# Reading the attention sums out of PSUM with two whole-bank copies

## The edit

`av_out` copies each bank whole, as fp32, into `avs[s]`, which lies in tiles 12 to 15 of `fused` (unused until the feed-forward stage), and raises `avfree` after each copy. The denominators are then copied from `avs` into `den`, from one half of the partitions to the other. GpSimd multiplies the numerators from `avs` by the reciprocals in two halves of 64 partitions. The factor 1 - w, which was applied to the numerators, is now applied to V when ScalarE copies it out of PSUM. The other lines are waits that go with it.

```diff
@@ -180,7 +180,6 @@
         et = sbt("et", [128, 10, 512], BF16)
         sigma = sbt("sigma", [128, 4, 512], BF16)
         sqb = sbt("sqb", [128, 2, 512], BF16)
-        num = sbt("num", [128, 512], BF16)
         den = sbt("den", [128, 512], F32)
         rm = sbt("rm", [128, 512], F32)
         tm = sbt("tm", [128, 2, 512], F32)
@@ -209,6 +208,8 @@
         lnst = [et[:, 4 * s:4 * s + 4, :].rearrange("p a t -> p (a t)") for s in range(2)]
         th = et[:, 8:10, :].rearrange("p a t -> p (a t)").bitcast(F32)
         ga = sqb[:, 0, :]
+        avs = [fused[:, 12 + 2 * s:14 + 2 * s, :].rearrange("p a t -> p (a t)").bitcast(F32) for s in range(2)]
         sig32 = sigma[:].rearrange("p a t -> p (a t)").bitcast(F32)
         nmean = sig32[:, 0:512]
         rstd = sig32[:, 512:1024]
@@ -359,6 +360,7 @@
             v.memset(epsc[:], EPS)
             v.memset(v_tm[:, :, :, 64:128], 1.0).then_inc(S["vinit"], 1)
             v.wait_ge(S["wcol"], 1)
             v.tensor_scalar(out=wcol[:, 1:2], in0=wcol[:, 0:1], scalar1=-1.0, scalar2=1.0,
                             op0=ALU.mult, op1=ALU.add).then_inc(S["csu"], 1)
 
@@ -472,6 +474,8 @@
                 elif kind == "u":
                     b, qt, it = key[1:]
                     v.wait_ge(S["ffree"], gi)
+                    if (b, qt, it) == (0, 0, 12):
+                        v.wait_ge(S["pt"], 64)
                     v.scalar_tensor_tensor(out=fused[:, it, :], in0=bank,
                                            scalar=su_s[:, 16 * qt + it:16 * qt + it + 1], in1=ga,
                                            op0=ALU.mult, op1=ALU.mult).then_inc(S["fuse"], 1)
@@ -486,19 +490,17 @@
             def av_out(P):
 
                 if P > 0:
-                    v.wait_ge(S["pt"], P)
-                v.wait_ge(S["av"], 32 * P + 31)
-                v.tensor_scalar(out=num[0:64, :], in0=avb[0][0:64, :], scalar1=wcol[0:64, 1:2], scalar2=None,
-                                op0=ALU.mult).then_inc(S["num"], 1)
-                v.tensor_copy(den[0:64, :], avb[0][64:128, :]).then_inc(S["avfree"], 1)
-                v.wait_ge(S["av"], 32 * P + 32)
-                v.tensor_scalar(out=num[64:128, :], in0=avb[1][64:128, :], scalar1=wcol[64:128, 1:2], scalar2=None,
-                                op0=ALU.mult).then_inc(S["num"], 1)
-                v.tensor_copy(den[64:128, :], avb[1][0:64, :]).then_inc(S["avfree"], 1)
+                    v.wait_ge(S["pt"], 2 * P)
+                for s in range(2):
+                    v.wait_ge(S["av"], 32 * P + 31 + s)
+                    v.tensor_copy(avs[s], avb[s][:]).then_inc(S["avfree"], 1)
+                v.wait_ge(S["avfree"], 2 * P + 2)
+                v.tensor_copy(den[0:64, :], avs[0][64:128, :]).then_inc(S["num"], 1)
+                v.tensor_copy(den[64:128, :], avs[1][0:64, :]).then_inc(S["num"], 1)
 
             def den_part(P, c):
                 if c == 0:
-                    v.wait_ge(S["avfree"], 2 * P + 2)
+                    v.wait_ge(S["num"], 2 * P + 2)
                 v.reciprocal(den[:, c * 128:(c + 1) * 128], den[:, c * 128:(c + 1) * 128]).then_inc(S["rcp"], 1)
 
             def elu_min(m, i4):
@@ -604,9 +606,11 @@
                 gi = KVI[key]
                 a.wait_ge(S["kv"], gi + 1)
                 if key[0] == "v":
+                    if key[1] == 0:
+                        a.wait_ge(S["csu"], 1)
                     a.activation(v_ev[:, key[1], :, 0:3:2, :],
                                  sbank[gi % 4][:].rearrange("p (a c d) -> p a c d", c=2, d=64),
-                                 AF.Copy).then_inc(S["kvfree"], 1)
+                                 AF.Copy, scale=wcol[:, 1:2]).then_inc(S["kvfree"], 1)
                 else:
                     a.activation(k_fm[:, key[2], key[1] * 512:(key[1] + 1) * 512], sbank[gi % 4][:],
                                  AF.Copy).then_inc(S["kvfree"], 1)
@@ -681,7 +685,7 @@
                 b, c = divmod(P, 16)
                 if c == 0:
                     g.wait_ge(S["x1a" if b == 0 else "x1b"], 16)
-                g.wait_ge(S["num"], 2 * P + 2)
+                g.wait_ge(S["avfree"], 2 * P + 2)
                 g.wait_ge(S["rcp"], 4 * P + 4)
                 g.wait_ge(S["pool"], n_own[0])
 
@@ -691,8 +695,11 @@
                     g.wait_ge(S["padd"], 4 * n_mem)
                 if n_mom:
                     g.wait_ge(S["stat"], 4 * n_mom)
-                g.tensor_tensor(pt[:], num[:], den[:], ALU.mult).then_inc(S["pt"], 1)
-                g.wait_ge(S["pt"], P + 1)
+                g.wait_ge(S["accz"], 2 if P >= 23 else 1)
+                g.tensor_tensor(pt[0:64, :], avs[0][0:64, :], den[0:64, :], ALU.mult).then_inc(S["pt"], 1)
+                g.wait_ge(S["pt"], 2 * P + 1)
+                g.tensor_tensor(pt[64:128, :], avs[1][64:128, :], den[64:128, :], ALU.mult).then_inc(S["pt"], 1)
+                g.wait_ge(S["pt"], 2 * P + 2)
                 own(g.tensor_tensor(x1s[b][:, c, :], x1s[b][:, c, :], pt[:], ALU.add))
 
             def mem_sum(m):
```

## The computation

```python
# x: [4, 2048, 2048]; 32 query heads in 4 groups, 8 key/value heads of 64
h = layernorm(x)
q, k, v = h @ Wq.T, h @ Wk.T, h @ Wv.T
probs = softmax(q_heads @ k_heads.T / 8)
a_dot = probs @ v_heads
sigma_q = elu(q)                                  # per query group
a_mem = (sigma_q @ memory) / (sigma_q @ memory_norm)
w = sigmoid(memory_weight)
x = x + a_dot * (1 - w) + a_mem * w
h = layernorm(x)
x = x + ((silu(h @ w_gate * s_gate) * (h @ w_up * s_up)) @ w_down) * s_down   # int8 weights
```

## Baseline

| what | value |
|---|---|
| time before, median of 3 runs | 2300.23 us (2297.6 to 2583.6) |
| profiled execution, its own time | 2298.22 us |
| span in the profile, slowest core | 2296.7 us (all cores 2288.5 to 2296.7) |
| TensorE busy | 2106.5 us, 92% |
| VectorE busy | 807.8 us, 35% |
| ScalarE busy | 781.8 us, 34% |
| GpSimd busy | 449.4 us, 20% |
| shares of the chain that ended last | TensorE 77%, VectorE 8%, ScalarE 6% |

### Its profile

One profiled execution on the slowest core, in us unless ns is written; L12 is line 12 of the kernel. 1 busy time (PEld: TensorE's weight loads), 2 busy tenths in 40 slices (PEclk: granted clock), 3 DMA queues, 4 the chain that ended last, 5 costly groups with the idle time before them and its releaser, 6 DMA issues.

```text
span 2296.7 us, 29891 instructions; the slowest of 8 cores (2288.5 to 2296.7 us)
## 1 busy us (share of the span) xinstructions
PE 2106.5 (92%) x9688; PEld 858.7 (37%) x9688; DVE 807.8 (35%) x1339; ACT 781.8 (34%) x1274; POOL 449.4 (20%) x605
## 2 busy tenths in 40 slices
PE   0998998898877888789999999999999999999999
PEld 0443222222222222234444444444444444444444
DVE  3643456555556544414322222222222222222222
ACT  1333886777999999401000000000000000000000
POOL 0000111341431444321111111111111111111111
PEclk9999999999999999999999999999999999999999
DMA  7433111110200000044444444445544444444446
GB/s 170 156 92 92 19 19 19 19 20 18 92 1 1 1 1 1 19 156 144 150 156 149 153 154 149 156 154 186 193 149 154 156 148 155 152 151 156 150 153 193
DMA packets 70803, 250.27 MB, mean 109 GB/s; under 512 B 8192, under 2 KB 8448, under 8 KB 68480
## 3 DMA queue, kind: packets, MB, share of 16 engines
q0 software_dynamic: 58608, 214.59, 29.9%
q1 hardware_dynamic: 12048, 33.76, 4.2%
HBM read 152.51 MB, written 8.39 MB: 70 GB/s over the span
## 4 chain that ended last, share of the span: by engine, by line
PE 77%; DVE 8%; ACT 6%; issue 5%; DMA 2%; POOL 1%; DVEq 0%; ACTq 0%; SPq 0%; POOLq 0%
PE pf L289 63%; PE pav L318 5%; ACT et L640 5%; PE ps L307 4%; PE ps L247 2%; DMA ring<-x 2%; PE ps L237 2%; DVE rm L448 1%; DVE qm L444 1%; DVE den L493 1%; DVE den L497 1%; DVE bias_s L415 1%; DVE num L495 1%; DVE q L436 1%; DVE bst L376 1%
## 5 line engine op out<-in xcount | busy, mean ns | idle before, releaser
L289 PE MATMUL pf<-q,ring 128*128 128x512 bf16 x4096 | 887.6, 379 | 21.7 <-DMA ring<-wf 21.0
L640 ACT ACTIVATE et<-ps,bias_s 128x512 bf16<-128x512 f32 x1024 | 620.2, 737 | 91.3 <-PE ps L309 87.8
L289 PEld LDWEIGHTS pf<-q,ring 128*128 128x128 bf16 x4096 | 401.0, 98 | 507.1 <-issue 25.6
L656 ACT ACTIVATE et<-pf,sg_s 128x512 f32<-128x512 f32 x128 | 87.9, 687 | 1196.5 <-PE pf L289 1196.5
L289 PE MATMUL pf<-fused,ring 128*128 128x512 bf16 x2048 | 443.3, 379 | 0.0
L677 POOL DMA_DIRECT2D ring<-wf x384 | 203.0, 529 | 1108.2 <-PE pf L289 1090.6
L318 PE MATMUL pav<-et,v_tm 128*128 128x512 bf16 x1024 | 312.0, 395 | 29.1 <-DVE den L497 16.5
L289 PEld LDWEIGHTS pf<-fused,ring 128*128 128x128 bf16 x2048 | 200.4, 98 | 241.6
L307 PE MATMUL ps<-q,k_fm 64*128 64x512 bf16 x512 | 203.4, 397 | 63.7 <-ACT et L640 63.2
L470 DVE SCALAR_TENSOR_TENSOR sqb<-et,pf 128x512 bf16<-128x512 f32 x128 | 88.0, 688 | 463.1 <-ACT et L656 463.1
L309 PE MATMUL ps<-q,k_fm 64*128 64x512 bf16 x512 | 206.2, 403 | 0.0
(11 more groups left out here) (93 smaller groups left out, 1029.0 us busy)
## 6 DMA issues: line engine op xcount, KB each, us to landing
ring<-wf POOLq DMA_DIRECT2D x384, 512.0 KB, 3.4
ring<-x SPq DMA_DIRECT2D x11, 1024.0 KB, 5.4
ring<-wqt POOLq DMA_DIRECT2D x16, 512.0 KB, 5.3
q<-x SPq DMA_DIRECT2D x5, 1024.0 KB, 4.8
x1a<-xt SPq DMA_DIRECT2D x1, 4096.0 KB, 20.3
x1b<-xt SPq DMA_DIRECT2D x1, 4096.0 KB, 18.1
yt<-x1a SPq DMA_DIRECT2D x16, 256.0 KB, 4.3
yt<-x1b SPq DMA_DIRECT2D x16, 256.0 KB, 4.2
```

What stands on the lines that cost most here:

```text
L289: ins = t.matmul(bank, w, rhs, start=(c == 0), stop=(c == n - 1))
L640: a.activation(et[:, (2 * n + s) % 10, :], sbank[2 * (n % 2) + s][:], AF.Exp, bias=bias_s[:, 2 * P + s:2 * P + s + 1], scale=0.125).then_i ...
L656: a.activation(th, fbank[GI[key] % 2][:], AF.Tanh, scale=sg_s[:, 16 * qt + it:16 * qt + it + 1]).then_inc(S["th"], 1)
```

## On the chip

The edit saved 1.6% of the run time.

The kernel after takes 2262.68 us (median of 4 runs). Against the kernel before, the ratio is 0.984, with a 95% interval of 0.9821 to 0.9859: a gain of 1.6%, about 37 us, where 2281 us were forecast and a range of 2270 to 2298 us. Medians are taken over all runs, while the ratios leave out the runs in which one die showed a lower clock than the other. The profiled execution took 2261.43 us, its span is 2259.6 us.

A forecast was written before the change was run, and what follows sets the result against it. TensorE was taken to bound the attention stage's first part, ScalarE the second. From 2300 us, 19 of 21 us of shorter bank waits came off, with zero for GpSimd, VectorE and the second part: 2281 us, range 2270 to 2298 us.

The forecast's parts named there:

- a forecast of 0.69 us: Attention stage, bank hand-over: one whole-bank 128x512 PSUM read to bf16 takes 0.69 us, freeing the second bank after about 1.4 us.
- fourteen waiting pairs times 1.5 us give 21 us: Attention stage, bank hand-over: second bank free 1.5 us sooner at 14 waiting pairs, 21 of 28.5 us of TensorE idle time.
- as some waits will move to VectorE's other work: Allowance on the hand-over gain in the attention stage: 19 of the 21 us are taken.
- nothing in the second part: Attention stage, second part, bounded by ScalarE: an earlier bank only lengthens the wait for ScalarE, gain zero.
- VectorE's work was expected to stay at 2.8 us for each pair: Attention stage: two moves within SBUF, at 0.69 us each, come after the release and keep VectorE's work per pair unchanged.
- The strongest counter-case: Attention stage: GpSimd's chain, 1.2 us longer in each of 32 pairs, surfaces through VectorE's waits: 38 us more, 2319 us.
- the 0.69 us of the same size out of PSUM that the prediction put in their place: Attention stage, behind the release: each 64x512 move within SBUF was assumed to cost as much as a PSUM read, 0.69 us.

## Review

### Why the prediction was right about the waits, and wrong about the size

**The main cause.** TensorE's next pair hardly waits any more for the two PSUM banks in the first part of the attention stage, where TensorE is the limit. That part went from 368.2 to 335.1 us. The gain has two terms: 20.6 us of waits for the banks are gone (26.1 to 5.5 us), and TensorE's products there take 14.1 us less (busy 330.6 to 316.4 us for the same 1425 matmuls), because the granted clock, which had fallen to 1.2 GHz behind seven of the 13 hand-overs there, stays at 2.4 GHz nearly throughout (0.95 to 0.99 in the mean). With the early release alone put into the old kernel the time was 2268.3 us; with the release put back to its old time in the new kernel it was 2306.0 us, with 2299.1 us for the kernel before.

**Right: how much of the waits would go.** The prediction said that the second bank would come free 1.5 us sooner at each of 14 pairs that wait, 21 us in all. The waits for the banks fell by 20.6 us in the first part (and from 2.4 us to none listed in the second). A whole-bank copy took 0.68 us, against a forecast of 0.69 us.

**Wrong: the sum had one term too few.** The step that failed is "fourteen waiting pairs times 1.5 us give 21 us", taken as the whole gain. It priced a wait at its own length. In the kernel before, a hand-over that left TensorE idle for 2.27 and then 1.13 us was followed by a stretch with the clock at 0.50, in which two products took 1.04 us instead of four. The profile of before gave the hint: the clock column read 0.95 in the first part, in which TensorE was the limit, so products at half speed lay on the path. The prediction quoted that row and gave the 0.95 no price; 0.05 of its 341 us is 17 us of missing clock, an estimate of the right size. With the term of 14.1 us the forecast would have been 2300 - 19 - 14 = 2267 us, within 0.2% of what was measured; most of the other 4 us of the miss is the second part, below.

That the waits make the clock fall was tested by filling them: 117 products with zero weights were put into the hand-overs of the old kernel, whose release stayed late. The clock of the part rose to 1.00 and the kernel took 2288.9 us instead of 2299.1 us, with more work for TensorE.

The Trainium skill, "TensorE: Matmul & The Clock Gate", section "What's actually happening", says that the throttled clock is the default state and that activity releases it, with two levels of 1.2 and 2.4 GHz. By that rule idle stretches can cost more than their length, and the trace agrees for seven of the 13 hand-overs: at the one looked at closely, the windows behind the wait read 0.50 and then 1.00 once TensorE had been busy. The Trainium skill, "TensorE: Matmul & The Clock Gate", section "A second HAM failure mode: psum-queue depth-cycling", tells of short idle times between groups of matmuls that make the clock go up and down; here the waits at the change of banks did so, at a price of 14.1 us.

**Right in size, not in reason: 19 us instead of 21, "as some waits will move to VectorE's other work".** TensorE's idle time in the first part did fall by 19.0 us, 1.6 us less than the waits for the banks. But what came back was not mainly VectorE's: the waits for it that the profile lists stayed (query maxima, 6.7 to 6.5 us) or grew by 0.4 us, and those for ScalarE grew by 1.0 us. That the allowance came out so close is luck.

**Nearly right: nothing in the second part.** That part, limited by ScalarE, became 3.7 us shorter (359.2 to 355.5 us), where zero was forecast. The prediction held that an earlier bank would only lengthen the wait for ScalarE there. That wait went from 60.3 to 59.8 us, and TensorE's waits for the banks (2.4 us) and for VectorE's reciprocals of the memory groups (1.8 us) are gone from the list. The clock stayed at 0.95.

**Right: VectorE and GpSimd don't carry the result.** VectorE's work was expected to stay at 2.8 us for each pair; two copies of 0.68 us and two moves within SBUF of 0.52 and 0.62 us make 2.5 us. The strongest counter-case was that GpSimd's longer product surfaces and makes it 2319 us. GpSimd did get 46 us busier (449.4 to 495.4 us, 1.4 us for each of 32 pairs), and VectorE waited longer for its sums (19.2 to 30.0 us over the run), but TensorE hardly waited for GpSimd: not at all on the slowest core, and 0.2 us on one of the other seven.

**What stays open.** Whether V scaled on its copy and the numerators on GpSimd bring anything is not settled: the whole change and the early release alone differ by 5.6 us, with intervals that overlap (0.9821 to 0.9859 and 0.9848 to 0.9883). The profiles, one execution of each, point to the second part: it took 354.2 to 357.0 us on the eight cores with the whole change and 358.0 to 359.9 us with the early release alone, where TensorE waited 3.4 us for VectorE's reciprocals of the memory groups. Open is also what exactly decides whether the clock falls behind a wait.

### What to carry to other kernels

When a PSUM bank is what the next product waits for, copy it out whole and release it, and do the splitting, scaling and moving between partitions from SBUF behind the release: a 128x512 copy took 0.68 us and a 64x512 one 0.68 or 0.69 us, so two reads of half a bank cost two copies. Where TensorE is the limit and the clock column reads below 1.00, look for stretches at 0.50 behind its idle times and price those at more than their length: here 20.6 us of waits gone brought 14.1 us more in faster products. Filling such a wait with products that change nothing is a test that tells the two terms apart.

### What the runs showed of the hardware that was not expected

More work for TensorE made the kernel faster: 117 added products, 25 us of them by their spacing, gave 2288.9 us instead of 2299.1 us, as the clock of the part rose from 0.95 to 1.00.

GpSimd's time for a product did not follow the number of partitions: 64x512 took 1.27 and 1.30 us, where 128x512 had taken 1.18 us (with one bf16 operand then, both in fp32 now); sums of 128x512 all in fp32 took 1.26 to 1.34 us in the same run. Splitting it in halves more than doubled it.

The moves of 64x512 fp32 within SBUF took 0.42 us in the median (0.52 and 0.62 us in the mean, as a few took up to 1.40 us), less than the 0.69 us of the same size out of PSUM that the prediction put in their place.
